# Gates, traces and result of a fused layer taken batch by batch into the turns of its banded attention, and its first projections in another order

**Profile.** How to read it: one execution, slowest core, us unless ns; L and a number is a source line. 1 busy time by engine, 2 the same in 40 slices (tenths; PEclk the granted TensorE clock), 3 DMA queues, 4 the chain that set the end, 5 groups by cost and what they waited for, 6 DMA issues and landing times.

```text
span 232.5 us, 5289 instructions
## 1 busy us (share of the span) xinstructions
PE 175.2 (75%) x1992; PEld 137.5 (59%) x1992; DVE 120.0 (52%) x362; ACT 101.9 (44%) x235; POOL 92.7 (40%) x142
## 2 busy tenths in 40 slices
PE   0789886878999998899998549949741006999990
PEld 0667655667776773356567257948631006999980
DVE  1376546496776450155534895397565001555530
ACT  2223462674755557545463507312482001555550
POOL 3281088047453370041311560080375730344452
PEclk9999999999999999999999959999965555999996
DMA  5651001994000000000009000000000329000000
GB/s 150 152 169 25 3 0 63 267 261 124 4 3 3 0 3 3 0 1 3 3 14 332 17 0 1 3 0 0 1 3 0 114 77 332 11 29 23 28 7 0
DMA packets 13638, 12.96 MB, mean 56 GB/s; under 512 B 2762, under 2 KB 11033, under 8 KB 13615
## 3 DMA queue, kind: packets, MB, share of 16 engines
q1 hardware_dynamic: 12454, 10.98, 16.6%
q0 software_dynamic: 864, 1.59, 2.0%
q10 hardware_dynamic: 296, 0.07, 0.1%
HBM read 9.06 MB, written 4.03 MB: 56 GB/s over the span
## 4 chain that ended last, share of the span: by engine, by line
PE 62%; DVE 17%; ACT 6%; issue 4%; DMA 4%; POOL 4%; ACTq 1%; DVEq 0%; POOLq 0%
PE ps L1102 7%; PE ps L728 6%; PE ps L1115 6%; PE ps L634 6%; PE ps L937 5%; PE ps L893 5%; DVE t_Qv L1541 4%; PE ps L629 4%; PE ps L869 3%; PE ps L856 3%; PE ps L640 3%; POOL z_dram L613 3%; PE ps L859 3%; PE ps L735 2%; DVE t_mx L1405 2%
## 5 line engine op out<-in xcount | busy, mean ns | idle before, releaser
L1327 ACT ACTIVATE t_vw_pad<-ps,t_b_tile 128x128 f32<-128x128 f32 x60 | 17.2, 368 | 32.6 <-PE ps L1102 32.6
L1169 ACT ACTIVATE t_P<-ps 128x512 f32<-128x512 f32 x32 | 17.4, 595 | 22.1 <-PE ps L760 22.1
L1405 DVE TENSOR_REDUCE t_mx<-ps 128x4 f32<-128x512 f32 x32 | 20.6, 685 | 12.1 <-PE ps L728 12.1
L618 POOL DMA_INDIRECT out_dram<-t_vw_pad,t_P x15 | 15.1, 1007 | 25.3 <-DVE t_vw_pad L1715 24.7
L937 PE MATMUL ps<-t_ema,t_Qv 128*128 128x128 f32 x128 | 17.1, 295 | 8.5 <-DVE t_Qv L1541 8.5
L937 PEld LDWEIGHTS ps<-t_ema,t_Qv 128*128 128x128 f32 x128 | 16.6, 209 | 10.0 <-DVE t_Qv L1541 9.2
L1182 ACT ACTIVATE t_P<-ps 128x512 f32<-128x512 f32 x32 | 16.5, 602 | 13.2 <-PE ps L859 13.2
L728 PE MATMUL ps<-t_Ks,t_Qv 32*128 32x128 f32 x256 | 19.6, 292 | 3.4 <-DVE t_mx L1405 1.4
L728 PEld LDWEIGHTS ps<-t_Ks,t_Qv 32*128 32x128 f32 x256 | 16.5, 194 | 7.0 <-issue 3.8
L1541 DVE SCALAR_TENSOR_TENSOR t_Qv<-t_prodT,t_mod,t_blend 128x128 f32<-128x128 f32 x48 | 19.4, 476 | 0.2
L735 PE MATMUL ps<-t_Qv,t_Ks 32*128 32x128 f32 x256 | 18.6, 283 | 0.0
(11 more groups left out here) (275 smaller groups left out, 404.1 us busy)
## 6 DMA issues: line engine op xcount, KB each, us to landing
t_Qw<-in_L_ffn_W_dram SPq DMA_DIRECT2D x1, 2048.0 KB, 10.5
z_dram<-t_empty_row SPq DMA_DIRECT2D x1, 1935.0 KB, 10.4
t_P<-z_dram SPq DMA_DIRECT2D x1, 1032.0 KB, 6.9
t_P<-z_dram SPq DMA_DIRECT2D x1, 645.0 KB, 4.4
t_rows<-in_fside_BxSxS_dram SPq DMA_DIRECT2D x2, 256.0 KB, 4.7
t_x_tok<-in_x_dram SPq DMA_DIRECT2D x2, 256.0 KB, 5.2
t_blend<-in_cond_dram SPq DMA_DIRECT2D x1, 512.0 KB, 4.0
t_P<-z_dram SPq DMA_DIRECT2D x1, 258.0 KB, 3.0
```

Of the source, the lines that this page charges most:

```text
L618: pool.indirect_dma_start(out=out.rearrange("b s c -> (b s) c"), out_offset=bass.IndirectOffsetOnAxis(zs[:, i, TOKEN:TOKEN + 1].bitcast(U3 ...
L1169: act.activation(P[:, u % NP, :], SCORE_BANKS[u % NM][:, :], ACT.Exp, scale=SCALE).then_inc(scores_read, 1)
L1327: m = act.activation(hsT[:, n % 2, cs], ps[n % 2][:, cs], ACT.Gelu, bias=b1_tile[:, n % 2, c:c + 1])
L1405: dve.tensor_reduce(mx[:, b, G * j:G * j + G], MAX_BANKS[u % NM][:, :].rearrange("p (g t) -> p g t", g=G), AX.X, ALU.max).then_inc(max_rea ...
```

**Timings so far.**

| | before |
|---|---|
| median of 3 runs (lowest to highest) | 234.91 us (231.99 to 237.47) |
| the profiled execution's own time | 234.68 us |
| its span | 232.5 us |
| TensorE busy, share of the span | 175.2 us, 75% |
| VectorE | 120.0 us, 52% |
| ScalarE | 101.9 us, 44% |
| GpSimd | 92.7 us, 40% |
| TensorE's granted clock, mean (at 135 to 140 us) | 0.919 (0.50) |
| chain that ended last | TensorE 62%, VectorE 17%, ScalarE 6%, GpSimd 4%, DMA 4% |

**Task.**

```python
x = x + attn(cond(x, fside, ...), ...)      # attention over the batch, then banded attention + norm
x = x + ffn(cond2(x, ...), ...)             # gated traces + norm, then one of 8 experts per token

# attn: 16 earlier tokens, sigmoid weights, no softmax
tau = sigmoid(einsum('bthd,bthwd->bthw', q, nb_k) / SCALE)
y   = x + einsum('bthw,bthwd->bthd', tau, nb_v).reshape(B, T, D) @ wo.T
x1  = (y - mu) * rsqrt(var + eps) * gamma + beta

# cond2
ctx    = causal_ema(x, tau_ctx)
wg     = sigmoid(concat([x, ctx]) @ Wg.T + bg)
gated  = x * wg
h1     = gelu(x @ Wn1.T + bn1)
mod    = 0.5 + sigmoid(h1 @ Wn2.T + bn2)                    # 8 numbers per token
traces = [causal_ema(gated * mod[..., d], tau_raws[d]) for d in range(8)]
temporal = sum_d traces[d] * softmax(blend)[d]
gate   = sigmoid(temporal @ Wtemp.T + btemp)
soma   = gelu(x @ Wsoma.T + bsoma)
out    = (soma * gate) @ Wout.T
z      = (out - mean) / sqrt(var + eps) * gamma + beta

# ffn
idx = argmax(z @ Wr + br)
```

**Modification.** The banded attention's turns get four more stages. In turn t the output and first normalisation belong to the batch one turn behind, the turned input, gate, hidden layer and soma to the batch two behind, modulation, blending and traces to the batch three behind, and output gate, output and second normalisation to the batch four behind. VectorE forms all eight blended products and both factors of the second normalisation; GpSimd keeps the inverse deviations. The router's weights are multiplied into the output weights once, so that the output matmul gives 8 logits beside its 128 columns; the transposes of the output are gone. The weights of this part are transposed before the banded attention. In front, the first ticks start when the first two batches are projected, and the projections of the next two follow between the ticks. The diff, cut to its core:

```diff
-        TURNS = WINDOW_AT + NB + 2
...
-        FRONT_AT = WINDOW_AT + HALF + 3
+
+        LAG_OUT, LAG_GATES, LAG_TRACES, LAG_RESULT = 1, 2, 3, 4
+        TURNS = WINDOW_AT + NB + LAG_RESULT
...
+                pe.matmul(bank_of(name)[0:NH1, 0:T], wn1T[:], batch(x1T, b), start=True, stop=True)
+                job_full(pe.matmul(bank_of(name)[:, T:2 * T], wC[:, 2, :], batch(x1T, b), start=True, stop=True), name)
...
+                dense(f"mod_{b}", batch(h1T, b), wn2T[:], ND)
...
+                pe.wait_ge(blend_vector, b + 1)
+                job_wait_free(pe, name)
+                for d in range(ND):
+                    m = pe.matmul(bank_of(name)[:, 0:T], Gb[:, b % NG, d, :], ema[:, 1 + d, :], start=(d == 0),
+                                  stop=(d == ND - 1))
+                    if d == ND - 2:
+                        m.then_inc(blend_used, 1)
                 job_full(m, name)
 
...
+                    job_wait_read(pe, "wR2")
+                pe.wait_ge(gated_soma_ready, b + 1)
+                dense(f"o_{b}", batch(gateT, b), wC[:, 4:6, :].rearrange("p k c -> p (k c)")[:, 0:OW], OW)
+
+
+            transpose_self(0)
             bias_columns()
-            transpose_self(0)
+            transpose_keys(0)
             input_biases()
+            project_q(0)
+            project_k(0)
             transpose_self(1)
-            project_q(0)
-            transpose_keys(0)
-            project_k(0)
-            project_q(1)
             transpose_keys(1)
-            project_k(1)
...
                 if t == 0:
+                    project_q(1)
                     project_self_k(0)
+                if t == 1:
+                    project_k(1)
+                    project_self_v(0)
                     transpose_self(2)
-                if t == 1:
-                    project_self_v(0)
-                    transpose_keys(2)
                 if t == 2:
                     self_scores(0)
                     project_v(0)
+                    transpose_keys(2)
                     project_q(2)
...
+                w = window_batch(t, 0)
+                if w is not None:
+                    window_scores(w)
+                w = window_batch(t, LAG_TRACES)
+                if w is not None:
+                    modulation(w)
+                w = window_batch(t, 0)
+                if w is not None:
+                    window_masks(w)
                 if b is not None:
                     pe.wait_ge(attn_ready, b + 1)
...
-                w = window_batch(t, 0)
-                if w is not None:
-                    window_scores(w)
...
-                if t == WINDOW_AT + 1:
+                if t == HAND[0] + 1:
+                    trace_weights()
+                    small_weights()
                     weights_window_out()
+                if t == HAND[0] + 2:
+                    router_job()
+                if t == HAND[0] + 3:
+                    router_product()
+                w = window_batch(t, LAG_RESULT)
+                if w is not None:
+                    output_gate(w)
+                w = window_batch(t, LAG_GATES)
+                if w is not None:
+                    input_turned(w)
                 if t == HAND[1]:
                     project_window(1)
+                w = window_batch(t, LAG_OUT)
+                if w is not None:
+                    window_values(w)
+                w = window_batch(t, LAG_RESULT)
+                if w is not None:
+                    output_of(w)
+                w = window_batch(t, LAG_OUT)
+                if w is not None:
+                    window_out(w)
+                w = window_batch(t, LAG_GATES)
+                if w is not None:
+                    input_gate(w)
+                    hidden_and_soma(w)
+                if t == HAND[1]:
                     project_window_v(1)
-                if t == HAND[1] + 2:
-                    trace_weights()
-                if t == HAND[1] + 3:
-                    small_weights()
-                if t == HAND[1] + 4:
-                    router_job()
-                if t == FRONT_AT:
...
-                if t == FRONT_AT + 1:
...
-                    evac("trS2_2", piece(s2T, 2))
+                    evac("q_1", piece(qd, 1), ecols[:, EQ:EQ + 1])
...
+                    evac("k_1", piece(Ks, 1), ecols[:, EK:EK + 1])
                     self_values(0)
+                    evac("trS2_2", piece(s2T, 2))
...
-                w = window_batch(t, 0)
-                if w is not None:
-                    window_weights(w)
+                w = window_batch(t, LAG_TRACES)
+                if w is not None:
+                    mod_sigmoid(w)
                 if t == HAND[0]:
                     window_projections(0)
+                w = window_batch(t, 0)
+                if w is not None:
+                    window_weights(w, range(2))
+                w = window_batch(t, LAG_RESULT)
+                if w is not None:
+                    output_gate(w)
+                w = window_batch(t, LAG_GATES)
+                if w is not None:
+                    input_turned(w)
+                w = window_batch(t, 0)
+                if w is not None:
+                    window_weights(w, range(2, G))
                 if t == HAND[1]:
                     window_projections(1)
-                if t == FRONT_AT:
...
+                w = window_batch(t, LAG_RESULT)
+                if w is not None:
+                    output_evac(w)
+                w = window_batch(t, LAG_GATES)
+                if w is not None:
+                    hidden_and_soma(w)
+                    gate_sigmoid(w)
+                w = window_batch(t, LAG_TRACES)
+                if w is not None:
+                    traces_evac(w)
+
             act.wait_ge(lgm_sub, 1)
             act.activation(gexp[:], gexp[:], ACT.Exp).then_inc(gexp_ready, 1)
 
...
+            def blended(b, ds):
+                if ds[0] == 0:
...
+                    dve.wait_ge(gated_ready, b + 1)
+                    dve.wait_ge(mod_ready, b + 1)
+                    if b >= NG:
+                        dve.wait_ge(blend_used, b - NG + 1)
+                for d in ds:
                     m = dve.scalar_tensor_tensor(Gb[:, b % NG, d, :], wgate[:, b, :], mod[:, b, d:d + 1],
                                                  blend[:, d, :], ALU.mult, ALU.mult)
-                m.then_inc(blend_vector, 1)
-
-            def gated_soma(group):
-                cs = tokens_of(GROUPS[group])
-                job_wait_read(dve, f"tg_{group}")
-                job_wait_read(dve, f"soma_{half_of(GROUPS[group][0])}")
-                dve.tensor_tensor(gateT[:, cs], gateT[:, cs], somaT[:, cs], ALU.mult).then_inc(gated_soma_ready, 1)
+                if ds[-1] == ND - 1:
+                    m.then_inc(blend_vector, 1)
...
+            def norm_z(b):
+                link(dve.scalar_tensor_tensor(z[:, b, :], o_raw[:, b, 0:D], mv[:, b, 0:1], gamma2[:], ALU.subtract, ALU.mult))
+                dve.scalar_tensor_tensor(z[:, b, :], z[:, b, :], rstd[:, b:b + 1], beta2[:], ALU.mult, ALU.add)\
+                    .then_inc(z_ready, 1)
...
+                w = window_batch(t, LAG_TRACES)
+                if w is not None:
+                    modulate(w)
+                    blended(w, range(0, 3))
+                w = window_batch(t, LAG_RESULT)
+                if w is not None:
+                    gated_soma(w)
+                w = window_batch(t, LAG_TRACES)
+                if w is not None:
+                    blended(w, range(3, ND))
+                if t == HAND[1]:
+                    queries(Qw, lambda a: cut(a, 1), "hq_1", range(G - 2), qw_vector)
+                w = window_batch(t, LAG_OUT)
                 if w is not None:
                     window_evac(w)
-                w = window_batch(t, 2)
+                w = window_batch(t, LAG_RESULT)
+                if w is not None:
+                    statistics_z(w)
+                w = window_batch(t, LAG_OUT)
                 if w is not None:
                     residual(w)
-                w = window_batch(t, 3)
+                w = window_batch(t, LAG_GATES)
+                if w is not None:
+                    gate_sums(w)
+                if t == HAND[1]:
+                    window_v(1)
+                w = window_batch(t, LAG_OUT)
                 if w is not None:
                     add_norm(w)
-
...
-            blended(0)
...
-            for b in range(1, NB):
-                blended(b)
...
+                w = window_batch(t, LAG_RESULT)
+                if w is not None:
+                    m = logits(w)
+                    if w == NB - 1:
+                        link(m)
+                    else:
+                        norm_z(w)
+
```

More of the change, by code:

```diff
@@ L189, in fused_layer @@
         Gb = q_room[:, 0:NG * ND * D].rearrange("p (k d c) -> p k d c", k=NG, d=ND)
-        gateT, h1T, oT = (v_room[:, i * NT:(i + 1) * NT] for i in range(3))
-        h1T = h1T[0:NH1]
```

(129 more changed lines are left out.)

335 lines of the change are left out of this document (92 added, 243 removed).

**After the run.** The kernel now needs 5.7% more time.

| | before | after |
|---|---|---|
| median (lowest to highest) | 235.84 us (231.99 to 237.47) | 246.71 us (246.29 to 247.12) |
| ratio, 95% interval | | 1.057 (1.045 to 1.069): slower |
| the profiled execution, its span | 234.68, 232.5 us | 247.12, 245.4 us |
| TensorE's granted clock, mean | 0.919 | 0.874 |

Medians are over all runs, ratios only over the runs within 1.5% of their kernel's fastest, so a ratio can differ from that of two medians.

A forecast was written before the change was run, and what follows sets the result against it. The prediction held that nothing saturates the rebuilt stretch, and added up work per turn. 3 us more there, less 2.3 (routing), 1.5 (front) and 3 (clock, shorter turns), gave about -4 us: 231 us, range 222 to 241.

The forecast's parts named there:

- The full turn of the merged stage: Banded attention's merged loop: a turn with all its stages filled was estimated at 9 us.
- The stage as a whole: First sigmoid of the banded attention to routing maximum: 88 us summed over turns, 3 us more than before.
- light turns: First three turns of the merged loop, not yet full: 4, 5 and 9 us, the last with the second projections.
- the run-out: Last four turns of the merged loop, as it empties: 8.5, 7, 5.5 and 4 us.
- A better clock and shorter turns: Merged turns: a better granted clock in the even mix and turns shorter than the serial sum may give 3 us.
- The front: Kernel's start: 256-wide work begins without waiting for the bias rows, bringing the first scores forward, 1.5 us.
- The routing: Behind the stretch: 64-element operations get cheaper without GpSimd normalising beside them, 2.3 us less.
- The rival: Merged loop: both table swaps exposed in eight turns, turns over 10 us, near 242 us; slower was given 0.23.

**Why the prediction was wrong: waits in the hand-over and the first turns, and a clock that fell.**

The prediction gave 231 us, with 222 to 241 as its range; the kernel takes 246.7 us. The main cause is shown: in the new order TensorE waits, in the hand-over to the banded attention and in the merged turns, the light ones above all, for operations that stand behind other work in ScalarE's and VectorE's queues, and its granted clock fell behind some of these waits. Moving two copies and filling waits with useless products, with every other part of the change kept, brings 246.7 us to 236.8, within 1.4% of the kernel before at the most (ratio 1.008, 1.001 to 1.014). The stage, from the first window sigmoid to the routing maximum, grew by 11.0 us. Of these 5.2 went with the clock: with useless products in the waits it held 1.00, and the stage took 89.3 us instead of 94.4. The other 5.8 us, and 3.45 in the hand-over, stay at full clock; with the two copies moved as well, hand-over and stage together took 101.9 us instead of 107.6.

The forecast was 3.8 us less, and the span grew by 12.9. Of the 16.7 us between, 11.0 lie in the stage, 3.45 in the hand-over and 2.6 in the front; the routing and the end take back 0.3.

- **The full turn of the merged stage, 9 us: right in its size, in part by luck.** It is 8.97 us. VectorE's price was too high: 385 ns was taken for a form undisturbed by GpSimd, but it is the mean of seven operations of about 320 ns and one of 811 beside GpSimd's work. A blended product took 347 ns, and VectorE's work came to 5.9 us a turn, not 7.4. TensorE's was too low, 8.25 us against 7 to 7.6, so TensorE, not VectorE, sets the turn. The order that the prediction named, blending ahead of the copy, does cost TensorE a wait of 0.73 us; with that copy moved ahead of three blended products the turn was 8.55 us, of which TensorE works 8.26.
- **The stage as a whole, 88 us from the first table load to the routing maximum: this step failed, in its first, light turns.** It took 95.7. The first three turns, put at 4, 5 and 9 us, took 6.1, 7.5 and 10.0; the five turns behind them, put at 45, took 44.6; the run-out, put at 25, took 27.5. The prediction added up work per turn, but at the start the time is waits: in the first 33.4 us of the stage TensorE works 26.0. It waited 2.13 us for the sigmoids of the first turn, and ScalarE waited 5.26 us in the third for the copy ahead of its sigmoids. The run-out's excess is the clock: in the same turns with the front's old order put back, at a clock of 0.98, it took 25.1 us, as estimated, while the first three turns still took 23.5 against 18, with one fall of the clock in them. With both copies moved and the waits filled the stage took 87.6 us, but that it meets the 88 is luck: its parts were 22.6, 40.9 and 24.1 us against 18, 45 and 25, and many of the waits are still there, under useless products.
- **A better clock and shorter turns, 3 us back: wrong in sign.** The stage's mean clock fell from 0.95 to 0.91, the kernel's from 0.919 to 0.874. Two falls follow waits: 0.73 us of work in 2.8 us, then 3.2 us at 0.50, which is 1.2 GHz; 0.32 in 2.2, then 2.8 us at 0.51. With useless products in the waits these stretches ran at 1.00. The Trainium skill, page "TensorE: Matmul & The Clock Gate", section "HAM oscillation — how this bites in real kernels", tells of waits for DMA between groups of matmuls that throttle the array; here the waits are for other engines, and the trace agrees with 0.50 and 0.51 behind these two. But such a wait does not decide it alone: with the front's old order put back the same turn had the same 0.32 us of work in 2.2, and the clock stayed at 1.00. What tips it is not shown. These executions price it: the stage took 94.4 us at 0.91, 90.6 with the same turns at 0.97, and 89.3 with fills at 1.00.
- **The front, 1.5 us earlier: given back.** The first row maximum came 3.2 us earlier (15.24 us against 18.45), the last ones 1.1 us later: a stretch of 10.5 us at a granted clock of 0.53 lies between. In two other executions of the new front, at a mean clock of 0.98, they came at 73.5 us, still not ahead of the 73.34 of before, so the clock is not all of it. Then came 3.45 us that the prediction didn't price at all, the hand-over to the banded attention, 18.31 us against 14.86. It now holds the weights' transposes, about 1.2 us, and a table load queued behind a copy that waits for a later transpose. With the first sigmoids ahead of that copy it took 15.97. With the old front the kernel took 247.3 us, so the front isn't the loss.
- **The routing, 2.3 us less: right.** 6.80 became 4.62 us, since the 64-element operations take 0.22 us without GpSimd normalising beside them.
- **The rival, both swaps exposed and turns over 10 us, 242 us: right in direction, wrong in mechanism.** Full turns take 8.97 us with the swaps and 8.98 without. Without any swap in the turns the kernel took 243.3 us, 3.4 less, and a part of that is the clock (0.95 over the stage against 0.91). The Trainium skill, page "ScalarE: Activation LUTs", section "What ACT_TABLE_LOAD costs", gives 1283 ns for a load, as these traces show, and about 2.66 us for a switch with its drain. Here a gelu ends at 113.49 us and the next function starts at 114.81, 1.3 us for the switch, and the measurement decides.

Why did no gain remain with the copies moved and the waits filled? Merging took no work from TensorE and didn't close its gaps. Before, it worked 69.7 of the stage's 83.5 us; the merged turns, where the clock was at 0.97, 70.7 of 90.6. With eight batches and four turns of lag only four turns, some 35 of 96 us, are full. Up to the last batch's normalised input the stage grew from 51.0 to 75.4 us, and what follows that input fell from 33.7 to 20.3: 24.4 paid for 13.4.

**What to carry to other kernels.**

When stages of several batches are merged into one loop, price the hand-over and the light turns as chains of waits, not as sums of work; with few batches the turns that aren't full are most of the loop. In every engine's queue, look for the operation that releases the busiest engine, and put it ahead of work that only the next turn needs. A wait of that engine can cost more than its length, where the trace shows its clock falling behind such waits; so read the clock of two executions before comparing their stages. And before a mean is taken for an undisturbed price, look at its smallest and its largest.

**What the runs showed of the hardware.**

- The mean of 476 ns for a blended product of 128x128 in the kernel before mixes two cases: the six from 132.1 to 135.7 us, beside GpSimd's share, took 764 to 881 ns on VectorE, and the eighteen from 137.9 to 142.3 us, behind it, 341 to 346. Without GpSimd's share all took 343 to 353. Of the 64-element operations behind the routing maximum, three with two inputs took 0.85 to 1.08 us before, and each ended about 0.09 us after an operation of GpSimd's, the first at 172.58 behind 172.49; a reduction with one input at 173.86, while GpSimd worked from 173.71 to 174.88, took 0.22. The Trainium skill, page "GPSIMD Engine Reference", section "1. Specifications", says that GpSimd shares its SBUF interfaces with VectorE and names two-input instructions as a case of contention. The trace agrees.
- TensorE's clock fell to half behind two short waits inside a busy stage (1.00 to 0.51 at 118.4 us), and useless products in those places kept it at 1.00. Behind the second of these waits it fell in one execution and not in another of the same turns, whose stage was 3.8 us shorter.
- Table loads ran while the next function's input was still awaited: at 137.07 us a load of 1.28 us began, and the function then still waited 1.02 us for TensorE. Of 20.5 us of loads at most some 3.4 were paid, by the medians with and without them.
